# Queries of the first two head groups turned a chunk earlier, and three max tiles placed beside the last two chunks

## The chip, the cores and the metric

The kernel runs on the 8 cores of one Trainium2 chip, one launch, without any exchange between the cores. The metric is the device time in microseconds (us) of the slowest core. Engines are called by their names in the profile: PE (TensorE matmul), PEld (its weight load), DVE (VectorE), ACT (ScalarE), POOL (GpSimd), SP (SyncE, which issues most DMAs).

## The reference

A transformer block on x of shape (2, 1024, 128), between two half-weighted expert layers:

```python
x = x + 0.5 * ffn(layernorm(x))
x = x + attn(layernorm(x))          # 16 heads of 8, ALiBi bias, softmax, projection
x = x + 0.5 * ffn(layernorm(x))
# ffn(x) = x + shared(x) + sum over the top 2 of 16 experts (sigmoid gate)
# shared and each expert: (silu(x @ wg) * (x @ wu)) @ wd, width 64
```

Each core owns 256 tokens of the output. It computes the first expert layer and the keys and values for all 1024 tokens of its batch entry, and the rest for its own 256.

## The kernel before

**First expert layer.** The 1024 tokens go in NS = 2 slabs of SLAB = 512. For each slab there are N = 9 chunks, the shared expert (chunk 0) and eight pairs of experts, so the layer has NS * N = 18 chunks, numbered n = 0 to 17. Chunk n is a chain over all engines: PE makes gate and up (`gate_up`, L1130, three matmuls each, issued two chunks ahead) and the routing weights of the chunk spread over its rows (`weights`, L1174, one matmul into a bank that only one chunk can hold at a time: it waits for `hidden` of the chunk before); ACT makes the silu (`silu_of`, L698); DVE multiplies silu by up (`gated_of`, L924) and that by the weights (`hidden_of`, L941); ACT rounds it (`hidden_high`, L705), POOL takes the remainder (`split_hidden`, L434; for chunk 17 DVE does it), and PE adds three matmuls of the down product (`down`, L1192), two chunks late, into one accumulator. `chunks` is the loop on PE, with hooks `before(n)`, `beside(n)` and `last(n)`.

**Attention begins inside it.** When slab 0 is done its norm is turned (n = 13), and PE makes the keys of slab 0 (bank 5, `aux_ps`) and the queries (bank 6, `shared_ps`, which the shared expert also uses). POOL splits the queries into a high and a low part (`split_query`, after its `split_hidden(14)`). Then the queries are turned: eight transposes of 128x128 (`turn_query`, L1259), two for each of four head groups, into the up banks 2 and 3 (`score_ps`), which are free when `gated` of chunk 17 is done. Of group 0, ACT copies heads 0 and 1 and DVE heads 2 and 3 to their rows of `q_heads` (`first_heads`, L726 and L978); of group 1 ACT copies all (`query_out`, L730) and POOL spreads it; of groups 2 and 3 ACT copies every head (`later_heads`, L736).

**Max tiles.** A head group has SLABS_TILES = 8 tiles for each slab of keys: `tile(b)` on PE is one 128x512 matmul of queries by keys (L1314), and `tile(b)` on DVE adds the bias and takes the row maximum (L994, 0.61 us from one to the next). They go through banks 0, 1 and 7 in turn. When all eight of group 0 are done, POOL splits the maxima, PE turns them, ACT copies them out (`maxima(0)`, L752), POOL puts them in the heads' rows, and the scores of group 0 (L1349, L1353), the exponentials on ACT (L759) and the products with the values (L1373) begin. From then on PE writes scores, tiles and products in a fixed order for eight passes of head groups.

**Order around the change.** Every engine works through one list written out by hand, waits on counters, and never reorders. On PE the tail of the layer is: down of chunk 13, weights of 17, down of 14 and 15, the transposes, down of 16, the values of slab 0 (L1268), down of 17, tiles 0 and 1, the turned sum of slab 1 (`turn_sum`, L1205), then tiles 2 to 10, each followed by a filler matmul (`keep_clock`, L1211). On ACT it is: silu of 17, `hidden_high` of 16 and 17, `first_heads`, `query_out`, `sum_out` (L712), `later_heads(2)`, the values' copy (L742), the load of the table for exponentials (L817), `later_heads(3)`, `maxima(0)`. On DVE: `gated` and `hidden` of 16, of 17, `split_hidden` of 17, `first_heads`, tiles 0 to 7, the update of x, its norm's moments, tiles 8 and on.

Of the kernel before, what the change touches and what calls it, by code (L numbers as in the profile page):

```python
# [24 lines left out]
P = 128  # L25
# [9 lines left out]
OWN = T // SHARING  # L35
# [163 lines left out]
LEAD = 18  # L199
TURN_AT = {0: 6, 1: 5, 2: 2, 3: 2}  # L200
# [7 lines left out]
def build_program(nc, d, x_in, x_out):  # L208
    with ExitStack() as ctx:
# [88 lines left out]
        def tile_of(b):  # L298
            return bank[(0, 1, 7)[b % 3]]
# [137 lines left out]
        with nc.Block() as block:  # L437
# [58 lines left out]
            def _(pool):  # L496
# [102 lines left out]
                for n in range(NS * N - 1):  # L599
# [12 lines left out]
                    if n == 14:  # L612
                        split_query()
                    if n == 5:
                        split_weights(pool, ffn1, 1)
# [3 lines left out]
                pool.wait_ge(q_zeros_s, NG)  # L619
                round_rows(0, 0)  # L620
# [41 lines left out]
            def _(act):  # L662
# [58 lines left out]
                def first_heads():  # L721
                    act.wait_ge(q_zeros_s, NG)
                    act.wait_ge(q_turned_s, 1)
                    for j in range(2):
                        rows = rows_of_head(j)
                        act.activation(q_heads[rows, 0, j], score_ps[0][rows, 0:OWN], ACT.Copy).then_inc(first_act_s, 1)  # L726

                def query_out():
                    act.wait_ge(first_dve_s, 2)
                    act.activation(q_turned[:, 1], score_ps[0][:, OWN:2 * OWN], ACT.Copy).then_inc(q_copied_s, 1)  # L730
# [81 lines left out]
                first_heads()  # L812
                query_out()
# [42 lines left out]
            def _(dve):  # L856
# [116 lines left out]
                def first_heads():  # L973
                    dve.wait_ge(q_zeros_s, NG)
                    dve.wait_ge(q_turned_s, 1)
                    for j in range(2, GH):
                        rows = rows_of_head(j)
                        dve.tensor_copy(q_heads[rows, 0, j], score_ps[0][rows, 0:OWN]).then_inc(first_dve_s, 1)  # L978
# [56 lines left out]
                for n in range(1, NS * N):  # L1035
# [15 lines left out]
                    if n == 14:  # L1051
                        keys_low(0)
                        query()
                split_hidden(dve, ffn1, NS * N - 1, last_hidden_low_s)
                first_heads()
                for b in range(LAST * SLABS_TILES):
# [44 lines left out]
            def _(pe):  # L1101
# [95 lines left out]
                def turn_sum(F, s):  # L1197
# [4 lines left out]
                    if F is ffn1 and s == NS - 1:  # L1202
                        pe.wait_ge(q_full_s, 1)
# [47 lines left out]
                def turn_query(n):  # L1251

                    if n == NS * N - 2:
                        pe.wait_ge(q_low_s, 1)
                        pe.wait_ge(ffn1.gated_s, NS * NCH)
                        for half in range(2):
                            for k in range(2 * NI):
                                g, i = 2 * half + k // NI, k % NI
                                ins = pe.transpose(score_ps[half][:, k * P:(k + 1) * P], q_blocks[:, i, g], ident)  # L1259
                            ins.then_inc(q_turned_s, 1)  # L1260
                    else:
                        pe.wait_ge(k_low_s, 1)
                        values(0)

# [14 lines left out]
                def beside(n):  # L1279
# [8 lines left out]
                    if n == 13:  # L1288
# [4 lines left out]
                        query()  # L1293

                def tile(b):
# [5 lines left out]
                    if b == 0:  # L1301
                        pe.wait_ge(ffn1.silu_s, NS * N)
# [8 lines left out]
                    if b >= 3:  # L1311
# [95 lines left out]
                tile(0)  # L1407
                tile(1)
                turn_sum(ffn1, 1)
                for b in range(2, 11):  # L1410
# [102 lines left out]
```

## Time and profile before

| | us |
|---|---|
| median of 3 runs | 161.52 (161.42 to 161.62) |
| the profiled execution, its own time | 158.97 |
| its span on core 1, the slowest | 157.2 |
| span of the other seven cores | 154.1 to 154.9 |
| PE busy | 141.9 (90%) |
| DVE busy | 104.4 (66%) |
| ACT busy | 90.4 (58%) |
| POOL busy | 87.8 (56%) |
| granted TensorE clock, mean by core | 0.992 to 0.997 |

All rows are of core 1. Its lag behind the others arises in the first 20 us: PE is busy 15.71 us there, 17.95 us on core 0. A matmul of 128x512 shows as 0.39 to 0.59 us, but those issued back to back start 0.23 us apart, since they overlap; so PE's progress is read from starts. A time in brackets behind an instruction is the engine's idle time before it, with the one that ended it.

### The profile page before, as it was taken

The numbers are of one execution on the slowest core, as the hardware profiler recorded it, in microseconds if no ns is written. First come the engines' busy times: TensorE is split into PE (matmuls) and PEld (weight loads), VectorE is DVE, ScalarE is ACT, GpSimd is POOL, SyncE is SP. The second block draws the span as 40 slices with busy tenths as digits, with TensorE's granted clock in tenths as the row PEclk, the third lists the DMA queues.
The fourth block names the chain that finished last, engine by engine and source line by source line (L and its number), as shares of the span: only waits on it lengthen the run. The fifth ranks groups of instructions, "written<-read, shape, count | busy, mean of one in ns | idle before, by whom it ended". The sixth has DMA issues, their size and how long they took to land.

```text
span 157.2 us, 2731 instructions; the slowest of 8 cores (154.1 to 157.2 us)
## 1 busy us (share of the span) xinstructions
PE 141.9 (90%) x848; PEld 92.0 (59%) x848; DVE 104.4 (66%) x296; ACT 90.4 (58%) x192; POOL 87.8 (56%) x144
## 2 busy tenths in 40 slices
PE   6858998999999999997998999999999878888981
PEld 2227664866775676764666566656554424667870
DVE  3238859599559475799977799987972102439861
ACT  3026396525653764593876667666688685315740
POOL 8152779778996567735694669691442500010860
PEclk9999999999999999999999999999999999999998
DMA  5899960000000044442021112000000000000000
GB/s 74 218 285 284 338 175 4 0 0 0 2 0 0 4 102 101 87 113 69 0 71 46 54 35 65 4 2 0 0 4 2 0 0 4 0 0 0 4 0 33
DMA packets 5661, 8.57 MB, mean 55 GB/s; under 512 B 816, under 2 KB 3312, under 8 KB 5520
## 3 DMA queue, kind: packets, MB, share of 16 engines
q1 hardware_dynamic: 5504, 8.33, 19.6%
q10 hardware_dynamic: 144, 0.08, 0.5%
q8 instruction: 7, 0.11, 0.3%
q14 instruction: 6, 0.05, 0.1%
HBM read 5.92 MB, written 0.13 MB: 38 GB/s over the span
## 4 chain that ended last, share of the span: by engine, by line
PE 59%; ACT 6%; DVE 5%; POOL 3%; issue 3%; POOLq 1%; DVEq 0%; ACTq 0%
PE psum L1373 10%; PE psum L1314 9%; PE psum L1130 9%; PE psum L1353 8%; PE psum L1192 6%; PE psum L1211 3%; PE psum L1349 2%; PE psum L1174 2%; PE psum L1385 2%; ACT probs L759 2%; DVE hidden L941 1%; PE psum L1268 1%; PE psum L1326 1%; POOL rstd L500 1%; PE psum L1243 1%
## 5 line engine op out<-in xcount | busy, mean ns | idle before, releaser
L759 ACT ACTIVATE probs<-psum 128x512 f32<-128x512 f32 x64 | 35.8, 605 | 16.6 <-PE psum L1353 10.4
L434 POOL TENSOR_TENSOR hidden_low<-hidden,hidden_high 128x512 fp32r<-128x512 f32 (+3 forms) x25 | 28.8, 1155 | 16.0 <-ACT hidden_high L705 15.7
L1314 PE MATMUL psum<-k_rows,q_heads 128*128 128x512 f32 x64 | 25.3, 415 | 0.1
L994 DVE CUSTOM_DVE_ANT_0 silu<-psum,decay 128x512 f32<-128x512 f32 x32 | 20.3, 687 | 3.6 <-PE psum L1314 3.5
L528 POOL CAST q_heads<-q_turned 32x256 fp32r<-32x256 f32 x36 | 14.2, 393 | 14.9 <-ACT q_turned L752 12.5
L987 DVE TENSOR_REDUCE top<-psum 128x1 f32<-128x512 f32 x32 | 20.3, 682 | 3.0 <-PE psum L1314 2.8
L705 ACT ACTIVATE hidden_high<-hidden 128x512 fp32r<-128x512 f32 (+3 forms) x27 | 15.0, 558 | 11.8 <-DVE hidden L941 11.8
L1353 PE MATMUL psum<-q_heads,k_rows 128*128 128x512 f32 x48 | 19.8, 443 | 0.6 <-ACT probs L759 0.6
L1130 PE MATMUL psum<-xT_high,w_gate_up_high 128*128 128x512 f32 (+1 forms) x51 | 19.7, 387 | 0.6 <-DVE w_gate_up_low L414 0.4
L941 DVE TENSOR_TENSOR hidden<-gated,psum 128x512 f32<-128x512 f32 (+1 forms) x24 | 14.3, 598 | 8.3 <-PE psum L1174 6.5
L1130 PE MATMUL psum<-xT_low,w_gate_up_high 128*128 128x512 f32 (+1 forms) x51 | 18.2, 357 | 0.0
L1130 PE MATMUL psum<-xT_high,w_gate_up_low 128*128 128x512 f32 (+1 forms) x51 | 18.2, 357 | 0.0
L1373 PE MATMUL psum<-probs,v 128*32 128x256 f32 x256 | 17.1, 385 | 0.9 <-ACT gated L766 0.9
L924 DVE TENSOR_TENSOR gated<-silu,psum 128x512 f32<-128x512 f32 (+1 forms) x24 | 14.2, 594 | 2.8 <-ACT silu L698 1.9
L698 ACT ACTIVATE silu<-psum 128x512 f32<-128x512 f32 (+3 forms) x27 | 13.9, 515 | 2.4 <-PE psum L1130 2.3
L1314 PEld LDWEIGHTS psum<-k_rows,q_heads 128*128 128x128 f32 x64 | 11.8, 188 | 5.8 <-issue 3.3
L500 POOL TENSOR_TENSOR rstd<-var_eps,half_power 128x4 f32<-128x4 f32 (+1 forms) x5 | 4.8, 952 | 14.4 <-DVE var_eps L864 14.3
L1353 PEld LDWEIGHTS psum<-q_heads,k_rows 128*128 128x128 f32 x48 | 8.7, 188 | 7.0 <-ACT probs L759 6.3
L1192 PE MATMUL psum<-hidden_high,w_down_high 128*128 128x512 f32 (+3 forms) x27 | 12.2, 453 | 0.0
L1130 PEld LDWEIGHTS psum<-xT_high,w_gate_up_high 128*128 128x128 f32 x51 | 9.8, 191 | 3.6 <-DVE gated L924 1.3
L559 POOL TENSOR_TENSOR probs<-probs,decay_exp 128x512 f32<-128x512 f32 x8 | 10.4, 1310 | 2.5 <-ACT probs L759 2.5
L1373 PEld LDWEIGHTS psum<-probs,v 128*32 128x32 f32 x256 | 6.6, 109 | 7.9 <-issue 2.9
(135 smaller groups left out, 257.7 us busy)
## 6 DMA issues: line engine op xcount, KB each, us to landing
decay_exp<-in_decay_exp_dram SPq DMA_DIRECT2D x1, 1024.0 KB, 12.4
decay<-in_decay_dram SPq DMA_DIRECT2D x4, 256.0 KB, 6.9
raw_rows<-keys_high SPq DMA_DIRECT2D x8, 128.0 KB, 2.6
x<-in_x_dram SPq DMA_DIRECT2D x2, 256.0 KB, 6.8
probs<-in_down_dram SPq DMA_DIRECT2D x1, 512.0 KB, 5.5
probs<-in_gate_up_dram SPq DMA_DIRECT2D x1, 512.0 KB, 7.0
q_all<-in_q_all_dram SPq DMA_DIRECT2D x1, 512.0 KB, 9.2
raw_rows<-keys_low SPq DMA_DIRECT2D x4, 128.0 KB, 2.7
```

Source lines behind the costliest of these rows:

```text
L434: eng.tensor_tensor(hid_parts[1][n % RING][rows, 0:F.width], hid[n % HID][rows, 0:F.width], hid_parts[0][n % RING][rows, 0:F.width].bitcas ...
L528: pool.tensor_copy(q_heads[rows, g, j], q_turned[rows, g]).then_inc(done, 1)
L705: act.activation(hid_parts[0][n % RING][rows, 0:F.width], hid[n % HID][rows, 0:F.width], ACT.Copy).then_inc(F.high_s, 1)
L759: act.activation(probs[:, w % SLOTS, 2 * pair:2 * pair + 2], score_of(u).rearrange("p (j t) -> p j t", j=2), ACT.Exp).then_inc(exp_s, 1)
L941: dve.tensor_tensor(to, gated[e % 2][:, 0:F.width], weights_of(F, e), ALU.mult).then_inc(F.hid_s, 1)
L987: dve.tensor_reduce(top[:, b:b + 1], tile_of(b), AX_X, ALU.max).then_inc(tile_free_s, 1)
L994: dve.tensor_tensor_reduce(junk[:, b % 2], tile_of(b), table, 1.0, -3.0e38, ALU.add, ALU.max, top[:, b:b + 1]).then_inc(tile_free_s, 1)
L1130: ins = pe.matmul(out, w_gu[a][:, at:at + P], xT[b][:, F.cols[s]], start=(k == 0), stop=(k == 2))
L1192: ins = pe.matmul(out_ps[:, 0:F.width], w_dn[a][rows, at:at + C], hid_parts[b][n % RING][rows, 0:F.width], start=(c == 0 and k == 0), stop ...
L1314: pe.matmul(tile_of(b), q_heads[:, g, j, i * P:(i + 1) * P], k_rows[:, g, at:at + SLAB], start=True, stop=True).then_inc(tile_s, 1)
L1353: ins = pe.matmul(score_of(u), k_rows[:, g, at:at + P], q_heads[:, g, heads].rearrange("p j t -> p (j t)"), start=True, stop=True)
L1373: ins = pe.matmul(acc_ps[j * JW:(j + 1) * JW], v_tiles[:, p * TPS + s, at:at + JW], probs[:, w % SLOTS, j], start=(s == 0), stop=(s == TPS ...
```

## The change

- The eight transposes are parted. Those of groups 0 and 1 go to the keys' bank (`aux_ps`) at the end of `beside(15)`, after the weights of chunk 16 and before the down product of chunk 13; those of groups 2 and 3 stay before the down product of chunk 16, in bank 3.
- `first_heads` (ACT and DVE) and `query_out` (ACT) read that bank, and stand in the two lists right behind chunk 15: on DVE ahead of `gated` of chunk 16, on ACT ahead of the silu of chunk 17.
- Tiles 0, 1 and 2 (BESIDE = 3) go through the shared expert's bank 6, one at a time: on PE behind the weights of chunk 17, behind the transposes of groups 2 and 3, and behind the values; on DVE behind `hidden` of 16, behind `hidden` of 17, and behind `split_hidden` of 17. Tiles 3 and 4 stand where 0 and 1 stood, and three filler matmuls fall away with the tiles that no longer stand among them.
- POOL rounds the rows of group 0 (`round_rows(0, 0)`) before `split_hidden(16)`, no longer behind it.

DVE before, from `gated` of chunk 15 on (`gated0`, `gated1` are its two buffers; L924 and L941 are `gated_of` and `hidden_of`, L978 the head copies, L994 the tiles):

```order
L924 TENSOR_TENSOR gated1<-silu,psum 128x512 [waits ffn1_hidden,ffn1_up,ffn1_silu]
L941 TENSOR_TENSOR hidden<-gated1,psum 128x512 [waits ffn1_weights,ffn1_gated,ffn1_hidden_low]
L924 TENSOR_TENSOR gated0<-silu,psum 128x512 [waits ffn1_hidden,ffn1_up,ffn1_silu]
L941 TENSOR_TENSOR hidden<-gated0,psum 128x512 [waits ffn1_weights,ffn1_gated,ffn1_hidden_low]
L924 TENSOR_TENSOR gated1<-silu,psum 128x512 [waits ffn1_hidden,ffn1_up,ffn1_silu]
L941 TENSOR_TENSOR hidden<-gated1,psum 128x512 [waits ffn1_weights,ffn1_gated,ffn1_hidden_low]
L434 TENSOR_TENSOR hidden_low1<-hidden,hidden_high1 128x512 [waits ffn1_hidden_high]
L978 CAST q_heads<-psum 32x256 [waits q_turned,q_zeros]
L978 CAST q_heads<-psum 32x256
L994 ISA silu,top<-psum,decay 128x512 [waits decay_0,tile]
```

and with the change:

```order
L928 TENSOR_TENSOR gated1<-silu,psum 128x512 [waits ffn1_hidden,ffn1_up,ffn1_silu]
L945 TENSOR_TENSOR hidden<-gated1,psum 128x512 [waits ffn1_weights,ffn1_gated,ffn1_hidden_low]
L982 CAST q_heads<-psum 32x256 [waits q_turned,q_zeros]
L982 CAST q_heads<-psum 32x256
L928 TENSOR_TENSOR gated0<-silu,psum 128x512 [waits ffn1_hidden,ffn1_up,ffn1_silu]
L945 TENSOR_TENSOR hidden<-gated0,psum 128x512 [waits ffn1_weights,ffn1_gated,ffn1_hidden_low]
L998 ISA silu,top<-psum,decay 128x512 [waits decay_0,tile]
L998 ISA top 128x1
L928 TENSOR_TENSOR gated1<-silu,psum 128x512 [waits ffn1_hidden,ffn1_up,ffn1_silu]
L945 TENSOR_TENSOR hidden<-gated1,psum 128x512 [waits ffn1_weights,ffn1_gated,ffn1_hidden_low]
L998 ISA silu,top<-psum,decay 128x512 [waits tile]
L998 ISA top 128x1
```

The two copies (L982) stand ahead of chunk 16, and a tile stands between chunks 16 and 17 and another behind chunk 17.

PE before, from the weights of chunk 16 on (`hidden_high1` is the buffer of chunk 13, L1174 the weights):

```order
L1174 MATMUL psum<-wT,select 128x512 [waits ffn1_hidden]
L1192 MATMUL psum<-hidden_high1,w_down_high 128x512 [waits ffn1_hidden_high]
L1192 MATMUL psum<-hidden_high1,w_down_low 128x512
L1192 MATMUL psum<-hidden_low1,w_down_high 128x512 [waits ffn1_hidden_low]
L1174 MATMUL psum<-wT,select 128x512 [waits ffn1_hidden]
L1192 MATMUL psum<-hidden_high2,w_down_high 128x512 [waits ffn1_hidden_high]
L1192 MATMUL psum<-hidden_high2,w_down_low 128x512
```

and with the change:

```order
L1181 MATMUL psum<-wT,select 128x512 [waits ffn1_hidden]
L1272 MATMUL psum<-early,q_all 128x128 [waits keys_low,q_low]
L1272 MATMUL psum<-early,q_all 128x128 x3
L1199 MATMUL psum<-hidden_high1,w_down_high 128x512 [waits ffn1_hidden_high]
L1199 MATMUL psum<-hidden_high1,w_down_low 128x512
L1199 MATMUL psum<-hidden_low1,w_down_high 128x512 [waits ffn1_hidden_low]
L1181 MATMUL psum<-wT,select 128x512 [waits ffn1_hidden]
L1334 MATMUL psum<-k_rows,q_heads 128x512 [waits first_heads_act,q_done,rows_rounded_0]
L1199 MATMUL psum<-hidden_high2,w_down_high 128x512 [waits ffn1_hidden_high]
L1199 MATMUL psum<-hidden_high2,w_down_low 128x512
```

Four transposes (L1272) follow the weights of chunk 16, and tile 0 (L1334) follows those of chunk 17.

The diff:

```diff
--- before.py
+++ after.py
@@ -197,6 +197,8 @@
 PAIR = 2
 UNITS = GH * TPS // PAIR
 LEAD = 18
+
+BESIDE = 3
 TURN_AT = {0: 6, 1: 5, 2: 2, 3: 2}
 TURN_LATER = 3
 THIRD = 2 * UNITS
@@ -296,7 +298,7 @@
             return mx_ps if G > 0 else acc_ps
 
         def tile_of(b):
-            return bank[(0, 1, 7)[b % 3]]
+            return shared_ps if b < BESIDE else bank[(0, 1, 7)[b % 3]]
 
         def score_of(u):
 
@@ -611,13 +613,14 @@
                         pool.tensor_scalar(w_q, w_q, SCALE, None, ALU.mult).then_inc(scaled_q_s, 1)
                     if n == 14:
                         split_query()
+                    if n == 15:
+                        pool.wait_ge(q_zeros_s, NG)
+                        round_rows(0, 0)
                     if n == 5:
                         split_weights(pool, ffn1, 1)
                     if n in (6, 7, 8, 9):
                         pool.memset(q_heads[:, n - 6].bitcast(F32), 0.0).then_inc(q_zeros_s, 1)
 
-                pool.wait_ge(q_zeros_s, NG)
-                round_rows(0, 0)
                 round_rows(0, 1)
                 plain_heads()
                 round_rows(0, 2)
@@ -723,11 +726,11 @@
                     act.wait_ge(q_turned_s, 1)
                     for j in range(2):
                         rows = rows_of_head(j)
-                        act.activation(q_heads[rows, 0, j], score_ps[0][rows, 0:OWN], ACT.Copy).then_inc(first_act_s, 1)
+                        act.activation(q_heads[rows, 0, j], aux_ps[rows, 0:OWN], ACT.Copy).then_inc(first_act_s, 1)
 
                 def query_out():
                     act.wait_ge(first_dve_s, 2)
-                    act.activation(q_turned[:, 1], score_ps[0][:, OWN:2 * OWN], ACT.Copy).then_inc(q_copied_s, 1)
+                    act.activation(q_turned[:, 1], aux_ps[:, OWN:2 * OWN], ACT.Copy).then_inc(q_copied_s, 1)
 
                 def later_heads(g):
                     act.wait_ge(q_turned_s, 2)
@@ -809,8 +812,9 @@
                     hidden_high(ffn1, n)
                     if n == 13:
                         keys_high(0)
-                first_heads()
-                query_out()
+                    if n == 15:
+                        first_heads()
+                        query_out()
                 sum_out(ffn1, 1)
                 later_heads(2)
                 values(0)
@@ -975,7 +979,7 @@
                     dve.wait_ge(q_turned_s, 1)
                     for j in range(2, GH):
                         rows = rows_of_head(j)
-                        dve.tensor_copy(q_heads[rows, 0, j], score_ps[0][rows, 0:OWN]).then_inc(first_dve_s, 1)
+                        dve.tensor_copy(q_heads[rows, 0, j], aux_ps[rows, 0:OWN]).then_inc(first_dve_s, 1)
 
                 def tile(b):
 
@@ -1051,9 +1055,12 @@
                     if n == 14:
                         keys_low(0)
                         query()
+                    if n == 15:
+                        first_heads()
+                    if n >= 16:
+                        tile(n - 16)
                 split_hidden(dve, ffn1, NS * N - 1, last_hidden_low_s)
-                first_heads()
-                for b in range(LAST * SLABS_TILES):
+                for b in range(BESIDE - 1, LAST * SLABS_TILES):
                     tile(b)
                     if b == 7:
                         update(ffn1, 1)
@@ -1200,7 +1207,7 @@
                         pe.wait_ge(F.x_s, s)
                     pe.wait_ge(F.hid_s, min((s + 1) * N, (F.ns - 1) * N) + 1)
                     if F is ffn1 and s == NS - 1:
-                        pe.wait_ge(q_full_s, 1)
+                        pe.wait_ge(tile_free_s, BESIDE)
                     for k in range(F.tps):
                         ins = pe.transpose(shared_ps[:, k * P:(k + 1) * P], out_sb[:, k * P:(k + 1) * P], ident)
                     ins.then_inc(F.turned_s, 1)
@@ -1251,16 +1258,19 @@
                 def turn_query(n):
 
                     if n == NS * N - 2:
-                        pe.wait_ge(q_low_s, 1)
                         pe.wait_ge(ffn1.gated_s, NS * NCH)
-                        for half in range(2):
-                            for k in range(2 * NI):
-                                g, i = 2 * half + k // NI, k % NI
-                                ins = pe.transpose(score_ps[half][:, k * P:(k + 1) * P], q_blocks[:, i, g], ident)
-                            ins.then_inc(q_turned_s, 1)
+                        turn_groups(score_ps[1], 2)
+                        tile(1)
                     else:
-                        pe.wait_ge(k_low_s, 1)
+                        pe.wait_ge(first_dve_s, 2)
+                        pe.wait_ge(q_copied_s, 1)
                         values(0)
+                        tile(2)
+
+                def turn_groups(to, first):
+                    for k in range(2 * NI):
+                        ins = pe.transpose(to[:, k * P:(k + 1) * P], q_blocks[:, k % NI, first + k // NI], ident)
+                    ins.then_inc(q_turned_s, 1)
 
                 def values(s):
                     for n in range(TPS):
@@ -1291,6 +1301,12 @@
                         keys(0)
                         pe.wait_ge(ffn1.x_s, 1)
                         query()
+                    if n == 15:
+                        pe.wait_ge(q_low_s, 1)
+                        pe.wait_ge(k_low_s, 1)
+                        turn_groups(aux_ps, 0)
+                    if n == 16:
+                        tile(0)
 
                 def tile(b):
                     G, r = divmod(b, SLABS_TILES)
@@ -1299,6 +1315,8 @@
                     if r == 0:
                         pe.wait_ge(rows_done_s[p], g + 1)
                     if b == 0:
+                        pe.wait_ge(q_full_s, 1)
+                    if b == BESIDE:
                         pe.wait_ge(ffn1.silu_s, NS * N)
                     if b < 2 * NI:
                         pe.wait_ge(first_act_s, j + 1)
@@ -1308,7 +1326,9 @@
                         pe.wait_ge(q_heads_s, j + 1)
                     elif p == 0:
                         pe.wait_ge(later_heads_s, (g - 2) * GH + j + 1)
-                    if b >= 3:
+                    if 0 < b < BESIDE:
+                        pe.wait_ge(tile_free_s, b)
+                    if b >= BESIDE + 3:
                         pe.wait_ge(tile_free_s, b - 2)
                     at = key_column(1, 0, i) if p == 1 else OWN if i == 0 else 0
                     pe.matmul(tile_of(b), q_heads[:, g, j, i * P:(i + 1) * P],
@@ -1404,10 +1424,10 @@
                 keep_warm(3)
                 chunks(ffn1, before, beside, turn_query)
                 pe.wait_ge(ffn1.hid_s, NS * N)
-                tile(0)
-                tile(1)
+                tile(3)
+                tile(4)
                 turn_sum(ffn1, 1)
-                for b in range(2, 11):
+                for b in range(5, 11):
                     tile(b)
                     keep_clock(bank[4], 1)
                 turn_maxima(0)
```

## Rows read from the trace of the kernel before

**Rows 1.** Chain that ended last, in order of time: start, us, what
```profile
60.02 0.70 DVE hidden L941
60.76 0.39 PE psum L1174
...
65.75 0.61 ACT out_sum L712
...
72.24 0.40 ACT q_turned L752
```

**Rows 2.** Timeline of PE, end of the chunks: start, us, instruction, idle before
```profile
59.49 0.39 PE L1174 MATMUL psum<-wT,select 96*128 96x512 bf16 x1
...
60.76 0.39 PE L1174 MATMUL psum<-wT,select 96*128 96x512 bf16 x1 [0.18 <-DVE hidden L941]
...
62.39 1.03 PE L1259 MATMUL psum<-early,q_all 128*128 128x128 f32 x8
...
65.32 0.40 PE L1192 MATMUL psum<-hidden_low,w_down_high 128*128 128x512 f32 x1
65.55 0.62 PE L1314 MATMUL psum<-k_rows,q_heads 128*128 128x512 f32 x2
66.40 0.66 PE L1205 MATMUL psum<-early,out_sum 128*128 128x128 f32 x4 [0.23 <-ACT out_sum L712]
...
73.68 0.47 PE L1349 MATMUL psum<-q_heads,k_rows 128*128 128x256 f32 x2 [0.54 <-POOL q_heads L528]
```

**Rows 3.** Timeline of DVE, the same stretch
```profile
58.29 0.68 DVE L924 TENSOR_TENSOR gated<-silu,psum 128x512 f32<-128x512 f32 x1
60.02 0.69 DVE L941 TENSOR_TENSOR hidden<-gated,psum 128x512 f32<-128x512 f32 x1 [1.05 <-PE psum L1174]
60.62 0.68 DVE L924 TENSOR_TENSOR gated<-silu,psum 128x512 f32<-128x512 f32 x1
61.40 0.69 DVE L941 TENSOR_TENSOR hidden<-gated,psum 128x512 f32<-128x512 f32 x1
62.84 1.27 DVE L434 TENSOR_TENSOR hidden_low<-hidden,hidden_high 128x512 fp32r<-128x512 f32 x1 [0.76 <-ACT hidden_high L705]
64.15 0.88 DVE L978 CAST q_heads<-psum 32x256 fp32r<-32x256 f32 x2
65.99 0.69 DVE L994 CUSTOM_DVE_ANT_0 silu<-psum,decay 128x512 f32<-128x512 f32 x1 [0.96 <-PE psum L1314]
...
67.33 0.69 DVE L994 CUSTOM_DVE_ANT_0 silu<-psum,decay 128x512 f32<-128x512 f32 x1
...
70.39 0.69 DVE L994 CUSTOM_DVE_ANT_0 silu<-psum,decay 128x512 f32<-128x512 f32 x1
```

**Rows 4.** Timeline of ACT, the same stretch
```profile
63.08 0.78 ACT L726 ACTIVATE q_heads<-psum 32x256 fp32r<-32x256 f32 x2 [0.27 <-PE psum L1259]
...
65.75 0.60 ACT L712 ACTIVATE out_sum<-psum 128x512 f32<-128x512 f32 x1 [0.30 <-PE psum L1192]
...
69.86 1.56 ACT L736 ACTIVATE q_heads<-psum 32x256 fp32r<-32x256 f32 x4
72.24 0.39 ACT L752 ACTIVATE q_turned<-psum 128x256 f32<-128x256 f32 x1 [0.81 <-PE psum L1326]
```

**Rows 5.** Timeline of POOL: low part of the queries, and rounding of the rows
```profile
58.56 0.88 POOL L514 TENSOR_TENSOR q_all<-q_full,q_all 128x256 f32<-128x256 f32 x1
...
62.74 2.06 POOL L521 CAST k_rows<-raw_rows 128x768 fp32r<-128x768 f32 x2
```

**Rows 6.** Busy time by stretch; PE's granted clock follows POOL
```profile
84.00:88.00 4.00, 3.59 (x32) 2.44 (x32) 3.06 (x10) 2.07 (x5) 2.73 (x4) 1.00 0.31 83
...
92.00:132.00 40.00, 37.86 (x317) 21.66 (x317) 24.93 (x52) 28.55 (x63) 18.61 (x45) 1.00 0.04 11
```

**Rows 7.** The page's clock in 40 slices of the span
```profile
PEclk9999999999999999999999999999999999999998
```

**Rows 8.** PE's waits over the whole span: us in total, times, longest
```profile
PE psum L1105 <- DVE x_n L882: 2.1, 2, 1.7
```

## The prediction

> **What bounds the kernel now.** I read the chain of waits first, then the timelines of PE, DVE, ACT and POOL around the end of the first expert layer, then the busy time by stretch.
>
> The chain runs through the place that the change touches [rows 1]: `hidden` of chunk 16 on DVE at 60.02, weights of 17 on PE at 60.76, from there PE alone to the end of the down product, then `sum_out` on ACT at 65.75, and the copy of the first maxima (`maxima(0)`) on ACT at 72.24. Between 60.76 and 65.32 PE is the bound: it issues back to back [rows 2]. DVE has gaps there, 1.05 us before `hidden` of 16 and 0.76 before `split_hidden` of 17 [rows 3]. Behind it, DVE's eight tiles run from 65.99, the last starting at 70.39 [rows 3]. ACT is packed from `sum_out` at 65.75 to the end of `later_heads(3)` at 69.86 + 1.56 = 71.42, and then idle for 0.81 us until `maxima(0)` at 72.24 [rows 4]. The first scores follow on PE at 73.68 [rows 2]. From 92 to 132 PE is busy 37.86 of 40 us [rows 6], so what the scores lose at their start there is little room to win back.
>
> **Step 1, the head copies go ahead of chunk 16.** PE issues the weights of 16 at 59.49, and a matmul of that size every 0.23 us (65.32 to 65.55) [rows 2], so the four transposes can start at 59.72. Their data is there: POOL's low part ends at 58.56 + 0.88 = 59.44 [rows 5]. Now the eight transposes start at 62.39 [rows 2] and ACT's first copy, which needs the first four, at 63.08 [rows 4]: 0.69 later. So the copies start at 60.41. DVE's two take 0.88 [rows 3], of which some 0.08 overlaps the next instruction, as its neighbours do (0.69 long, 0.61 apart); `gated` of 16 starts at 61.2 where it stood at 58.29, and `hidden` of 16 follows 0.78 behind, as for chunk 17 (60.62 to 61.40) [rows 3], at 61.98. It was 60.02: **1.96 us late**. The gap of 1.05 us can't take the copies, because they come ready only after it has passed, and in front of `gated` as well. ACT's silu of 17 also moves behind two copies and `query_out`, to about 61.7, and is ready at 62.3 (it takes 0.6), before DVE wants it.
>
> **Step 2, the tail of the chunks.** Weights of 17 follow `hidden` of 16 by 0.74 (60.02 to 60.76) [rows 2, 3]: 62.72. Tile 0 is issued 0.23 later, and DVE starts it 0.44 behind that (65.55 to 65.99) [rows 2, 3], at 63.39. `gated` of 17 follows 0.61 later at 64.00 and `hidden` of 17 at 64.78. PE issues six down matmuls from 63.18 to 64.56 and needs `gated` of 17 (ends 64.68) for the other four transposes. They cost half of 62.39 to 63.18, 0.4 us [rows 2], so tile 1 is at about 65.2, down of 16 at 65.4, the values (eight short matmuls like the transposes, 0.8) at 66.1, tile 2 at 66.9, and two matmuls of the last down at 67.15 and 67.4. DVE starts tile 1 at 65.64, then `split_hidden` of 17 at 66.3, which takes 1.27 [rows 3] and ends at 67.6: the third matmul waits for it and starts at about 67.65. It was 65.32 [rows 2]: **2.33 us late**. That is 1.96 from step 1, and 0.37 of waits and tiles that now stand in the tail. POOL's earlier rounding of the rows (2.06 us for two groups [rows 5]) costs nothing: the one that moves falls where POOL waits for chunk 16, and split 16 only moves with its `hidden`. No DMA is on this path.
>
> **Step 3, what was gained for it.** `sum_out` moves to 68.08. DVE has three tiles behind it by then; tiles 3 and 4 pass while PE waits, and tile 5 takes the place of tile 2, some 0.93 us behind the turned sum (66.40 to 67.33) [rows 2, 3]. So tile 5 starts at 69.66 and tile 7 at 70.88, against 70.39 [rows 3]: on DVE all but **0.5 us** of the 2.33 is given back by three tiles of 0.61. But `maxima(0)` stands in ACT's list behind `later_heads(3)`, and that list hangs on `sum_out`: its end moves from 71.42 to 73.75. Of 2.33 us the idle 0.81 [rows 4] takes its part, **1.5 us** is left. What is late next is ACT, not DVE: the maxima lie turned in their bank at about 72.7 and wait a microsecond. Three filler matmuls less are worth nothing, since PE waits for DVE among them.
>
> **Step 4, from there on.** The first scores move from 73.68 to about 75.2, and exponentials, tiles from 11 on and the second slab's norm hang on them or on PE's order. PE's idle time is 0.41 us from 84 to 88 and 2.14 us from 92 to 132 [rows 6]; most of it is the same chain's own waits, so I let all of it stand. **Sum: +1.5 us.** On the profiled execution that is 158.97 + 1.5 = 160.5 (its span 157.2 to 158.7). That execution lies 2.55 us under the median of the runs, 161.52; I carry the difference over unchanged: 163.0, or 0.9% slower. The measurement can tell about 0.2% here (0.32 us).
>
> **Bounds.** The trace has no transposes between the weights and a down product, nor a tile between chunks. Low end: the tail hides all that is added in it and ACT's list closes up by some tenths, or later waits take up half: +0.7. High end: ACT's 0.81 of slack is lost as well, because copies of `later_heads` meet other users, and the whole 2.33 arrives: +2.4.
>
> **A rule weighed.** A transpose in this trace costs PE 0.1 us from one to the next (eight from 62.39 to 63.18) [rows 2]. The Trainium skill, "TensorE: Matmul & The Clock Gate", section on the PE-mode transpose, gives about 275 ns for one of 128x128 in a kernel. By that, four would hold the copies 0.7 us longer and the sum would be +2.2; the trace has a duration for the very same instruction, so the rule is not taken.
>
> **The rivals.**
> - *Only later waits give it back.* The shift arrives at the first scores, but DVE comes to them with its tiles done, and PE and ACT close gaps that stand between 74 and 92. For: PE has idle time there. Against: tiles from 11 on are issued behind scores, so DVE can't run ahead. Half of the shift stays: +0.7, 162.2.
> - *Nothing is absorbed.* ACT's idle 0.81 us is not free, or the three round trips from PE to DVE through one bank cost more than 0.37. For: the bank serves one tile at a time. Against: each tile has a full down product beside it. +2.4, 163.9.
> - *Faster* (the other side). The copies fall into DVE's gap before `hidden` of 16, the chunks keep their times, and three tiles (3 x 0.61 = 1.8 us) leave the stretch before the maxima. Price: ACT's list then ends at 71.42 as now, so `maxima(0)` can move by at most 0.81 us: 160.7. It decides where `hidden` of 16 starts: not later than 60.02, and the copies must end by 58.97 + 0.1 or behind `gated`. Against: their transposes can't start before 59.44 by POOL [rows 5] nor before 59.72 by PE, and DVE's list puts the copies ahead of `gated`. Only if copies were ready two microseconds sooner than the rows say would this hold.
> - *The clock.* PE now waits some 1.8 us for the weights of 17, then twice more for shorter times. If its granted clock fell from 2.4 to 1.2 GHz there, matmuls would start 0.46 apart in place of 0.23 until it rose, which over the 20 or so left in the tail is 4 to 5 us: 167. Against: the longest wait of PE for one thing is 1.7 us now [rows 8], and the page shows the clock at nine tenths or more in all slices but the last [rows 7]. [...]
> - *No difference.* Gain and loss cancel: DVE's 1.8 us against 2.3, with ACT's list not in the way. 161.5 to 162.0.
>
> **How the numbers follow.** Forecast (+1.5, with some tenths to each side) 0.62; half given back (+0.7) 0.12; nothing absorbed (+2.4) 0.12; faster 0.07; no difference 0.04; the clock 0.03. Slower by over 0.2%: 0.62 + 0.12 + 0.12 + 0.03 = 0.89, of which I take 0.01 to no difference for small shifts: 0.88, 0.05 and 0.07. The range from 162.2 to 163.9 holds the first three, 0.86 in all; their outer halves leave it near 8 in 10.
>
> **What would show it.** Right: on DVE the two copies stand 1.5 us or more behind `hidden` of 15 and `gated` of 16 directly behind them; `hidden` of 16 is 2 us later against the weights of 16; PE waits some 1.8 us for the weights of 17; the third matmul of the last down product waits for DVE's `hidden_low`; ACT goes from `later_heads(3)` to `maxima(0)` without idle time, and the chain runs there through ACT. Wrong: DVE's copies end before `gated` of 16 was due, or ACT still idles before `maxima(0)` while DVE's eighth tile comes earlier than now, or the time between `maxima(0)` and the end of the kernel differs by more than half a microsecond from now.

## The result, and the profile after

The kernel with the change takes 164.0 us (median of 4 runs, 163.07 to 164.83), the one before 161.56 us on the same chip (median of 4 runs, 161.42 to 161.62). By these medians it is 2.4 us or 1.5% slower, where 1.5 us or 0.9% was forecast. The ratios in this document are taken from fast runs alone, so they differ from those of the medians: here the ratio is 1.035, with an interval from 1.021 to 1.048, since the fast runs of the kernel before are shorter than those four (its profiled execution took 158.97). On another chip, in the first experiment below, it was 1.015 (1.008 to 1.023). In the kernels here about a fifth of the cores get through the first 20 us some 2.5 us late, as core 1 did before, and the time of a run is that of its slowest core; so most comparisons below are made by core.

Span and mean granted clock of single cores in the profiled execution after the change:

```profile
core 0: 156.3 us, clock 0.996
core 1: 157.2 us, clock 0.983
...
core 3: 163.0 us, clock 0.965
core 4: 157.4 us, clock 0.984
core 5: 163.0 us, clock 0.964
```

Two things are to be seen. No core is as short as the 154.1 to 154.9 us of before: core 0, whose clock was as high as then, takes 156.3, or 1.8 us more than its 154.5. And cores 1, 3, 4 and 5 have a lower mean clock, down to 0.964. Cores 3 and 5, which set the time, are late from the start and lose clock as well.

**The order of the lists.** PE on core 0 after the change (start, duration, instruction, idle time before it in brackets); it answers to [rows 2]:

```profile
56.91 0.39 PE L1181 MATMUL psum<-wT,select 96*128 96x512 bf16 x1
57.14 0.60 PE L1272 MATMUL psum<-early,q_all 128*128 128x128 f32 x4
57.50 0.48 PE L1199 MATMUL psum<-hidden_high,w_down_high 128*128 128x512 f32 x1
...
60.29 0.39 PE L1181 MATMUL psum<-wT,select 96*128 96x512 bf16 x1 [1.85 <-DVE hidden L945]
...
65.08 0.39 PE L1199 MATMUL psum<-hidden_high,w_down_low 128*128 128x512 f32 x1
65.31 0.40 PE L1199 MATMUL psum<-hidden_low,w_down_high 128*128 128x512 f32 x1
...
72.87 0.47 PE L1369 MATMUL psum<-q_heads,k_rows 128*128 128x256 f32 x2 [1.57 <-POOL q_heads L530]
```

and the same core before:

```profile
56.84 0.39 PE L1174 MATMUL psum<-wT,select 96*128 96x512 bf16 x1
...
58.11 0.39 PE L1174 MATMUL psum<-wT,select 96*128 96x512 bf16 x1 [0.18 <-DVE hidden L941]
...
71.03 0.47 PE L1349 MATMUL psum<-q_heads,k_rows 128*128 128x256 f32 x2 [0.54 <-POOL q_heads L528]
```

The weights of 17 follow those of 16 after 3.38 us, where it was 1.27, with a wait of 1.85 us on `hidden`. The first scores come 1.84 us later, and PE now waits 1.57 us for them in place of 0.54, since its four fillers are through long before. The four transposes cost 0.36 us. The last matmul of the down product starts at 65.31, 0.23 us behind the one before it: PE waits for nothing there.

DVE on core 0, answering to [rows 3]:

```profile
57.85 0.88 DVE L982 CAST q_heads<-psum 32x256 fp32r<-32x256 f32 x2 [2.06 <-PE psum L1272]
58.76 0.69 DVE L928 TENSOR_TENSOR gated<-silu,psum 128x512 f32<-128x512 f32 x1
59.54 0.69 DVE L945 TENSOR_TENSOR hidden<-gated,psum 128x512 f32<-128x512 f32 x1
...
62.34 0.69 DVE L945 TENSOR_TENSOR hidden<-gated,psum 128x512 f32<-128x512 f32 x1
...
63.84 0.69 DVE L436 TENSOR_TENSOR hidden_low<-hidden,hidden_high 128x512 fp32r<-128x512 f32 x1
...
68.54 0.69 DVE L998 CUSTOM_DVE_ANT_0 silu<-psum,decay 128x512 f32<-128x512 f32 x1
```

The copies are ready 2.06 us after DVE asked for them, and `gated` of 16 stands behind them. `hidden` of 16 starts 2.63 us after the weights of 16 (0.53 before), that of 17 at 62.34. The eighth tile is at 68.54: 67.74 on this core before, so 0.80 late.

ACT on core 0, answering to [rows 4], and below it the same core before:

```profile
65.74 0.60 ACT L715 ACTIVATE out_sum<-psum 128x512 f32<-128x512 f32 x1 [1.99 <-PE psum L1199]
66.24 1.56 ACT L739 ACTIVATE q_heads<-psum 32x256 fp32r<-32x256 f32 x4
67.82 0.60 ACT L745 ACTIVATE v<-psum 128x512 f32<-128x512 f32 x1
68.44 1.28 ACT L821 ACT_TABLE_LOAD   x1
...
69.85 1.56 ACT L739 ACTIVATE q_heads<-psum 32x256 fp32r<-32x256 f32 x4
71.43 0.38 ACT L755 ACTIVATE q_turned<-psum 128x256 f32<-128x256 f32 x1
```

```profile
63.09 0.60 ACT L712 ACTIVATE out_sum<-psum 128x512 f32<-128x512 f32 x1 [0.29 <-PE psum L1192]
...
69.59 0.38 ACT L752 ACTIVATE q_turned<-psum 128x256 f32<-128x256 f32 x1 [0.83 <-PE psum L1326]
```

`sum_out` is 2.65 us late, every instruction from there to `maxima(0)` follows the one before it at once, and the 0.83 us of idle time ahead of `maxima(0)` are gone: it is 1.84 us late, and so is the end (156.3 against 154.5).

**The clock.** Busy time in slices of 2 us on core 4 after the change; the granted clock is the third number from the end:

```profile
58.00:60.00 2.00, 0.29 (x2) 0.00 (x0) 1.85 (x4) 1.32 (x4) 0.71 (x1) 1.00 0.11 31
60.00:62.00 2.00, 1.85 (x5) 1.58 (x6) 0.93 (x4) 0.63 (x1) 1.11 (x1) 0.56 0.77 178
62.00:64.00 2.00, 2.00 (x9) 1.52 (x8) 1.15 (x2) 0.63 (x1) 1.87 (x5) 0.58 0.05 18
64.00:66.00 2.00, 2.00 (x15) 1.83 (x14) 1.56 (x3) 0.00 (x0) 1.41 (x3) 1.00 0.71 160
```

PE works for only 0.29 of the 2 us from 58 to 60 and then has 0.56 and 0.58 of its clock in the next two, so it is mostly at the lower level, 1.2 in place of 2.4 GHz. Its down matmuls start 0.43 us apart there, and 0.23 apart once the clock is back:

```profile
60.15 0.55 PE L1181 MATMUL psum<-wT,select 96*128 96x512 bf16 x1 [1.85 <-DVE hidden L945]
...
60.91 0.63 PE L1199 MATMUL psum<-hidden_high,w_down_high 128*128 128x512 f32 x1
61.34 0.63 PE L1199 MATMUL psum<-hidden_high,w_down_low 128*128 128x512 f32 x1
...
64.24 0.39 PE L1199 MATMUL psum<-hidden_high,w_down_high 128*128 128x512 f32 x1
64.47 0.39 PE L1199 MATMUL psum<-hidden_high,w_down_low 128*128 128x512 f32 x1
```

On core 1 it falls at the other long wait, the one for the first scores:

```profile
72.00:74.00 2.00, 0.71 (x3) 0.57 (x4) 1.24 (x6) 0.60 (x1) 1.73 (x5) 0.88 0.00 1
74.00:76.00 2.00, 2.00 (x8) 1.81 (x9) 0.85 (x3) 1.18 (x2) 1.66 (x3) 0.50 0.00 0
76.00:78.00 2.00, 2.00 (x9) 1.28 (x7) 1.85 (x7) 1.65 (x5) 0.52 (x1) 0.77 0.00 0
```

Cores 3 and 5 lose it at the first of the two waits (0.58 and 0.57, 0.50 and 0.64 in 66 to 70). Both also had 0.83 in their first 20 us. Some late cores of the kernel before lose clock as well: 25 of the 108 late ones in the runs below have a mean clock of 0.972 to 0.974 and take 159.3 to 160.3 us.

### The profile page after: what moved, and what is told of

Read it like the earlier page. It is cut to its first block, busy times and chain, and to the rows that moved or that the text cites. A ratio compares the mean times of both kernels' runs of the same rounds, so it can differ in the third digit from the quotient of the medians.

```text
span 163.0 us, 2725 instructions; the slowest of 8 cores (156.1 to 163.0 us)
## 1 busy us (share of the span) xinstructions
PE 144.7 (89%) x845; PEld 95.0 (58%) x845; DVE 104.5 (64%) x296; ACT 90.3 (55%) x192; POOL 87.2 (54%) x144
## 4 chain that ended last, share of the span: by engine, by line
PE 44%; ACT 7%; DVE 3%; issue 2%; POOL 2%; POOLq 0%; ACTq 0%; DVEq 0%
PE psum L1393 10%; PE psum L1334 8%; PE psum L1373 8%; PE psum L1137 4%; PE psum L1199 4%; PE psum L1369 2%; ACT q_heads L739 2%; PE psum L1405 2%; ACT probs L762 1%; PE psum L1278 1%; PE psum L1218 1%; PE psum L1346 1%; ACT gated L769 1%; POOL q_heads L530 1%; PE psum L1181 1%
## 5 line engine op out<-in xcount | busy, mean ns | idle before, releaser
L1334 PE MATMUL psum<-k_rows,q_heads 128*128 128x512 f32 x64 | 25.6, 420 | 0.1
L1137 PE MATMUL psum<-xT_high,w_gate_up_high 128*128 128x512 f32 (+1 forms) x51 | 20.5, 402 | 0.6 <-DVE w_gate_up_low L416 0.4
L1137 PE MATMUL psum<-xT_high,w_gate_up_low 128*128 128x512 f32 (+1 forms) x51 | 18.9, 371 | 0.0
L1137 PE MATMUL psum<-xT_low,w_gate_up_high 128*128 128x512 f32 (+1 forms) x51 | 18.9, 370 | 0.0
L1334 PEld LDWEIGHTS psum<-k_rows,q_heads 128*128 128x128 f32 x64 | 11.9, 190 | 4.8 <-issue 2.3
L1137 PEld LDWEIGHTS psum<-xT_high,w_gate_up_high 128*128 128x128 f32 x51 | 10.3, 202 | 3.7 <-DVE gated L928 1.3
```

The lines of the kernel that those rows point to most:

```text
L1137: ins = pe.matmul(out, w_gu[a][:, at:at + P], xT[b][:, F.cols[s]], start=(k == 0), stop=(k == 2))
L1334: pe.matmul(tile_of(b), q_heads[:, g, j, i * P:(i + 1) * P], k_rows[:, g, at:at + SLAB], start=True, stop=True).then_inc(tile_s, 1)
```

## The experiments

Theory A: the order of the lists alone. Theory B: A, and the clock falls in the two waits of PE that A makes. All runs, by core (the 10th percentile stands for a core without lag or loss of clock, called undisturbed below; 12 cores with a mean clock near 0.83, which came up in three of the kernels, the one before among them, are left out; a mean clock under 0.99 is called low):

| kernel | runs | a core at its 10th percentile | median core | cores with a mean clock under 0.99 | time, median |
|---|---|---|---|---|---|
| before | 60 | 154.4 | 154.7 | 25 of 474 | 159.3 |
| the change | 10 | 156.2 | 157.8 | 49 of 80 | 163.9 |
| head copies behind chunk 16 | 12 | 154.7 | 155.3 | 42 of 92 | 159.9 |
| only DVE's copies there | 6 | 154.8 | 155.3 | 21 of 48 | 160.2 |
| maxima(0) first | 10 | 155.3 | 156.7 | 45 of 80 | 163.3 |
| both waits filled | 6 | 156.2 | 156.6 | 2 of 46 | 161.4 |
| second wait filled | 6 | 156.2 | 157.7 | 29 of 48 | 162.2 |
| no tiles in the tail | 7 | 156.1 | 157.8 | 32 of 56 | 162.3 |
| before, maxima(0) first | 12 | 154.4 | 154.6 | 6 of 96 | 159.2 |
| before, four fillers less | 6 | 154.4 | 155.2 | 24 of 48 | 160.7 |
| the three edits together | 24 | 153.7 | 153.9 | 13 of 192 | 158.5 |

**The change once more.**

> The kernel with the change, once more. Theory A (order of the lists alone: hidden of chunk 16 is 2 us late behind the head copies, ACT hands on 1.8 us of it): 1.1% slower than before, on every core alike. Theory B (A, and PE's granted clock falls on some cores in its new waits): the slowest core is 1.5 to 2.5% slower, cores at a mean clock of 0.99 show A's 1.8 us, those under 0.98 more.

1.015 (1.008 to 1.023), six runs. The interval holds the 1.1% of A and the 1.5% of B, so the ratio does not part them; the cores do. Undisturbed cores take 156.2 us as on the first chip. Over both chips' ten runs, and without the late cores, those at a mean clock of 0.98 took 157.4 us in the median and those at 0.97 took 158.7: 1.2 us more for one fall and 2.5 for two, of which none is in A. 49 of 80 cores have a low clock, and each of the ten runs has at least one of them.

**Head copies behind chunk 16.** On DVE and ACT:

```diff
-                    if n == 15:
+                    if n == 16:
                         first_heads()
                     if n >= 16:
                         tile(n - 16)
...
+                    if n == 16:
+                        first_heads()
+                        query_out()
                     hidden_high(ffn1, n)
-                    if n == 15:
-                        first_heads()
-                        query_out()
```

> The change, with the head copies of ACT and DVE placed behind the silu of 17 and behind gated and hidden of 16, and nothing else moved. Theory A: hidden of 16 is back at 0.5 us behind the weights of 16, the end of the down product is late by some 0.5 us in place of 2.65, which ACT's idle time takes: within 0.3% of before. If the three tiles in the tail cost the time and not the copies' place (rival): still over 1% slower.

0.997 (0.989 to 1.005), no difference; 154.7 on an undisturbed core. DVE on core 6:

```profile
57.54 0.69 DVE L945 TENSOR_TENSOR hidden<-gated,psum 128x512 f32<-128x512 f32 x1 [1.05 <-PE psum L1181]
58.26 0.88 DVE L982 CAST q_heads<-psum 32x256 fp32r<-32x256 f32 x2
```

`hidden` of 16 is back at 0.53 us behind the weights of 16 (57.01) and the copies start behind it. So the place of two copies on each engine is worth 1.5 of 1.8 us. `sum_out` is 1.1 us late, not the 0.5 expected; ACT's idle time takes most of that. The first wait of PE is gone, the second is still 1.57 us, and 42 of 92 cores have a low clock.

**Only DVE's copies there**, ACT's as in the change (the first half of the diff above).

> The change with only DVE's two head copies placed behind gated and hidden of 16; ACT's copies stay ahead of the silu of 17. Theory A: DVE's place alone made hidden of 16 late, ACT's silu of 17 is ready in time either way, so an undisturbed core takes 154.7 us as in the second run. If ACT's place had a share: between 154.9 and 156.2 us.

154.8, against 154.7 with ACT's copies moved too: within 0.1 us, DVE's place is all of it. (The ratio, 1.010 from 0.984 to 1.037, tells nothing.)

**The change without tiles in the tail** (BESIDE = 0; all eight tiles behind the chunks).

```diff
-BESIDE = 3
+BESIDE = 0
...
-                    if n >= 16:
-                        tile(n - 16)
...
-                        tile(1)
...
-                        tile(2)
...
-                    if n == 16:
-                        tile(0)
...
```

> The change without its three tiles in the tail: the transposes and the head copies stand where the change has them, all eight tiles of group 0 stand behind the chunks as before. Theory A: hidden of 16 is late by 2.1 us as in the change, the end of the down product by 2.0 to 2.2 (2.65 with the tiles), and nothing is given back on DVE, so maxima(0) is late by the same 2.0 to 2.2: an undisturbed core takes 156.5 to 156.8 us, against 154.5 before and 156.2 with the change. Rival (the tiles cost it): under 155.5.

1.025 (1.017 to 1.032), and 156.1 on an undisturbed core: the loss stands without the tiles, so they are not its cause. It is smaller than the 156.5 to 156.8 expected; half of the transposes have left the tail, which saves some 0.4 us of PE there. ACT on core 5, to be read against 56.69, the weights of 16:

```profile
64.59 0.60 ACT L715 ACTIVATE out_sum<-psum 128x512 f32<-128x512 f32 x1 [2.49 <-PE psum L1197]
...
71.08 0.39 ACT L755 ACTIVATE q_turned<-psum 128x256 f32<-128x256 f32 x1 [0.82 <-PE psum L1340]
```

`sum_out` comes 7.90 us behind those weights (6.25 before, 8.83 with the tiles), and `maxima(0)` 14.39 behind (12.75 and 14.52), with its 0.82 us of idle time back in front. The tiles cost 0.93 us in the tail and take three tiles, 1.8 us, off DVE behind it, and ACT's list lets none of that through: in all they cost 0.1 us. (Only the first wait of PE is long here, 1.85 us; the second is 0.55.)

**maxima(0) first.**

```diff
-                later_heads(3)
                 maxima(0)
+                later_heads(3)
```

> The change, with ACT's copy of the first maxima ahead of its four copies of group 3. Theory A, step 3 (ACT's list hands the delay on, DVE has given back all but 0.8 us): maxima(0) comes right behind the turned maxima, 1.0 us sooner than in the change, and the kernel is 0.6% faster than the change. If DVE's tiles or PE decide: no difference to the change.

155.3, 0.9 us under the change (ratio to before 1.007, 1.002 to 1.013). On core 5, whose weights of 16 are at 56.84:

```profile
70.33 0.39 ACT L755 ACTIVATE q_turned<-psum 128x256 f32<-128x256 f32 x1 [0.46 <-PE psum L1346]
```

The copy waits for PE's transposes again and comes 13.49 us behind the weights. So ACT's list was what held the first scores, as step 3 has it. PE's second wait shrinks to 0.54 us, the first stays at 1.85, and 45 of 80 cores still have a low clock.

**The same order on the kernel before.**

> The kernel before, with ACT's copy of the first maxima ahead of its four copies of group 3. ACT was idle for 0.8 us ahead of it, so theory A expects no gain: maxima(0) comes when its transposes are done, the copies of group 3 fall behind it, and an undisturbed core stays at 154.5 us within 0.3. If ACT's list held the first scores before as well: 0.5 us faster or more.

154.4: no difference, since nothing was held there (0.994, from 0.979 to 1.009).

**Both waits filled.**

```diff
+                        if F is ffn1 and n == 16:
+                            pe.wait_ge(q_full_s, 1)
+                            keep_clock(shared_ps, 7)
                         if F is ffn1 and n + 1 < NS * N:
                             weights(F, n + 1)
...
-                keep_clock(aux_ps, 4)
+                keep_clock(aux_ps, 10)
```

> The change, with PE's two new waits filled with matmuls that nobody reads: seven before the weights of 17, ten in place of four before the first scores. No list of another engine moves. Theory B: the granted clock stays up on all cores in 56 to 80 us, and the slowest core is 1.1% over before. Theory A alone: no difference to the change. If fillers hold up the path: slower than the change.

PE on core 2:

```profile
60.28 0.39 PE L1181 MATMUL psum<-wT,select 96*128 96x512 bf16 x1 [0.22 <-DVE hidden L945]
...
70.11 2.60 PE L1218 MATMUL psum<-xT_high,w_gate_up_high 128*128 128x512 f32 x10
```

PE's first wait is down to 0.22 us and the ten fillers (L1218) stand in the second. The order costs what it did (156.2), and the falls are gone: 2 of 46 cores in place of 49 of 80; the median core is 1.2 us shorter and the median time 161.4 in place of 163.9. Work that nobody reads takes away what the order does not explain: 161.4 is 2.1 us over the 159.3 of before, of which the order is 1.8. (Ratio to before 1.016, from 1.008 to 1.025.)

**Only the second wait filled** (ten in place of four, none before the weights of 17).

> The change with ten fillers in place of four before the first scores, and none before the weights of 17. Theory B with both waits to blame: some cores still show a low clock between 58 and 66 us, none between 70 and 78. If only the second wait matters: no core under 0.99 that the filled kernel didn't have. If only the first matters: as many low cores as in the change.

29 of 48 cores have a low clock, all profiled falls lie between 60 and 68 us, and none from 70 on. So the first wait does it by itself, as the second did with the copies behind chunk 16.

**The kernel before, four fillers less** (`keep_clock(aux_ps, 4)` deleted).

> The kernel before without its four filler matmuls ahead of the first scores, so that PE waits there some 1.7 us at a stretch, and nothing else moves. Theory B: on a third to a half of the cores the granted clock falls to half between 70 and 80 us, each such core is 1.2 to 1.4 us longer, the others stay at 154.5. If a wait of that length does not move the clock, and it was something else in the change: as before, at most 1 core in 10 under 0.99.

PE's wait grows to 1.47 us (1.7 expected), no list of another engine changes, and half of the cores have a low clock. Core 1, the wait and two slices:

```profile
71.36 0.47 PE L1349 MATMUL psum<-q_heads,k_rows 128*128 128x256 f32 x2 [1.47 <-POOL q_heads L528]
```

```profile
72.00:74.00 2.00, 1.72 (x8) 1.64 (x9) 1.55 (x7) 1.55 (x3) 1.84 (x4) 0.70 0.00 0
74.00:76.00 2.00, 2.00 (x7) 1.61 (x7) 1.85 (x5) 1.44 (x4) 0.74 (x1) 0.50 0.00 0
```

Cores without a fall stay at 154.4 to 154.7. Those with one, without the late cores, take 154.7 to 155.9, in the median 155.4, so 0.9 us more, where 1.2 to 1.4 was expected. This shows the mechanism in a kernel without the change. The ratio is 1.018 (1.011 to 1.024), though no engine has more to do.

**The three edits together**: copies behind chunk 16, `maxima(0)` first, eight fillers.

> The change with three edits: head copies behind chunk 16's hidden and silu of 17 as in the second run, maxima(0) ahead of group 3's copies as in the third, and eight fillers in place of four before the first scores. Theory A and B together: the end of the down product late by 1.3 us, maxima(0) 0.9 us sooner than in the second run, undisturbed core 153.7 to 153.9 us against 154.5, hardly a core under 0.99 of the clock, slowest core 0.3 to 0.5% faster than before. If the gains don't add up (DVE's or PE's order decides behind the first scores): 154.5.

> The seventh run again, beside other runs of the kernel before: median of all cores 153.9 us against 154.7, undisturbed 153.7 to 153.8 against 154.4 to 154.5, one core in ten or fewer under 0.99.

ACT on core 2 of the first of these, whose weights of 16 are at 56.87:

```profile
64.21 0.60 ACT L715 ACTIVATE out_sum<-psum 128x512 f32<-128x512 f32 x1 [1.99 <-PE psum L1199]
...
68.87 0.39 ACT L755 ACTIVATE q_turned<-psum 128x256 f32<-128x256 f32 x1 [0.46 <-PE psum L1346]
```

`maxima(0)` comes 12.00 us behind them, 0.75 sooner than before, and an undisturbed core takes 153.7 us, 0.7 less. The median core is at 153.9 against 154.7. By whole runs the gain can't be told from none, 1.004 (0.995 to 1.012) and 0.995 (0.982 to 1.008), because cores that are late by 2.5 us from the start set the time of most runs in both. So the transposes a chunk sooner and tiles in the tail can bring 0.7 us by core; a gain in the metric, and the 0.3 to 0.5% expected of it, is not shown.

Across these kernels the shift of `maxima(0)` behind the weights of 16 and the shift of an undisturbed core go together: +1.77 and +1.8 (the change), +0.30 and +0.3 (copies behind 16), +0.74 and +0.9 (maxima first), +1.64 and +1.7 (no tiles), -0.75 and -0.7 (the three edits).

## Why the prediction was wrong

- **Step 1 held.** `hidden` of 16 was to be 1.96 us late and is 2.10 late against the weights of 16: the copies take 0.91 and not 0.80 to the next start.
- **Step 2 held in kind.** Forecast for the end of the down product 2.33, measured 2.58 (2.65 on the core, which is 0.07 late already). From the weights of 17 on the tail takes 5.02 us where it took 4.55: three tiles more and four transposes less, with the two tiles that stand behind short matmuls holding PE for 0.31 and 0.32 us to the next start in place of some 0.2. One sign did not come: the third matmul of the last down product does not wait for `split_hidden` of 17. It starts at 65.31, and `split_hidden` was done at 64.53, since it took 0.69 us where the sum has 1.27. The sum had that wait at under 0.1 us, so the miss cost it nothing.
- **Step 3 held.** ACT hands on what its idle time doesn't take: 1.77 against 1.5, the difference being that of step 2. DVE is 0.8 late in place of 0.5.
- **Step 4 held on a core that keeps its clock**, +1.8 against +1.5: later waits gave nothing back.
- **What failed is the clock, which the sum puts at nothing.** It stood among the rivals, at 0.03 and outside the range. Its evidence against was one row, a wait of 1.7 us [rows 8] on a core that kept its clock [rows 7]: one core of one execution. It is a wait that late cores have at about 10 us, and others lost their clock behind it: with `maxima(0)` first on the kernel before, core 3 waited 1.69 us until 9.89 and stood at 0.50 from 12 to 16 us, while core 5 waited the same 1.69 us and stayed at 1.00. Where only one of the two new waits was long, 44 to 60% of the cores had a low clock. And the chance takes no account of the time being that of the slowest of eight cores: a loss that half the cores have is in nearly every run.
- **Its price was off the other way**, 4 to 5 us. Without the late cores, a core with one fall took 1.4 to 1.6 us more than one with none where the first wait alone was long, and 0.4 to 0.9 us more where it was the second. The 4 to 5 us left the clock low for the whole tail; on core 4 the down matmuls were 0.23 us apart again at 64.24, four us after PE resumed.
- **The sum and the range.** The forecast of +1.5 us was a sum of waits on a core that keeps its clock. The order alone gives 161.56 + 1.8 = 163.4, inside the range; with the clock the median went to 164.0, past the 163.9. Two of the four runs (163.07 and 163.36) lie in the range, so that the median fell 0.1 us outside is chance; the missing term is not. The two runs above it are set by cores at a mean clock of 0.964 to 0.965; those of the profiled run fell once at the start and once in the tail. That the measurement could tell 0.2% was taken from three runs within 0.2 us of each other; the four of the change lie 1.8 us apart.

The transposes started 0.09 us apart (57.14 to 57.50 for four), so the figure of the Trainium skill, "TensorE: Matmul & The Clock Gate", section on the PE-mode transpose, was rightly left aside. The same page says, in its section on psum-queue depth-cycling, that in one kernel frequent short idle times of PE between groups of matmuls made its clock go up and down between its two levels. The rows agree in kind, and go further: here a single wait of 1.47 us was followed by a fall on about half of the cores.

## What to carry to other kernels

Work moved forward on a queue that runs in order must be ready when its turn comes: ask for the time at which its input lands, not only whether the engine has a gap nearby. A gap that has passed by then can't take it. A gain on one engine is worth no more than the next list in the chain lets through; look for what stands there in front of the instruction that is to profit. And when a change makes PE wait longer, count the clock as a cost, for the slowest of the cores, or fill the wait.

## What the runs showed of the hardware

- A single wait of PE of 1.47 to 1.85 us, with dense work on both sides, was followed by a fall of the granted clock on about half of the cores (42 of 92, 21 of 48, 24 of 48 for the second wait alone, 45 of 80, 32 of 56, 29 of 48 for the first). Fillers that cut both waits to some 0.2 us left 2 of 46. The same wait moves the clock on one core and not on another; what decides is not shown. A fall at the first wait cost 1.4 to 1.6 us, one at the second 0.4 to 0.9.
- DVE and POOL seem to hold each other up. POOL in the kernel before, DVE there, and POOL after the change, all on core 0:

```profile
60.09 2.06 POOL L521 CAST k_rows<-raw_rows 128x768 fp32r<-128x768 f32 x2
62.86 1.76 POOL L528 CAST q_heads<-q_turned 32x256 fp32r<-32x256 f32 x4 [0.71 <-ACT q_turned L730]
64.98 0.83 POOL L521 CAST k_rows<-raw_rows 128x768 fp32r<-128x768 f32 x1 [0.36 <-DMA raw_rows<-keys_low]
```

```profile
60.19 1.28 DVE L434 TENSOR_TENSOR hidden_low<-hidden,hidden_high 128x512 fp32r<-128x512 f32 x1 [0.76 <-ACT hidden_high L705]
```

```profile
63.04 2.21 POOL L530 CAST q_heads<-q_turned 32x256 fp32r<-32x256 f32 x4
```

DVE's `split_hidden` of 17 has two operands in SBUF. In the kernel before it starts 0.10 us behind POOL's first 128x768 cast and takes 1.28 us; that cast takes 0.83, as a single one does (64.98), and the second takes 1.30. With the tiles ahead of it, it starts at 63.84 among POOL's four 32-row casts and takes 0.69, and the cast that starts behind it at 63.95 takes 0.83 where the others take 0.39 to 0.40. On cores 3, 4 and 5 of that execution DVE comes behind those four casts, and they take 1.77 again. Neither kernel needs the time on POOL, but the sum of step 2 had 1.27 for DVE. The Trainium skill, "SBUF — State Buffer", section on the two separate sides, says that a VectorE instruction with two inputs in SBUF and a GpSimd instruction that reads SBUF exclude each other for the length of an instruction; the rows agree: whichever starts second takes longer, DVE by 0.59 us behind a long cast, a cast of POOL by 0.44 to 0.47 behind DVE. No run tried it by itself.
